# Turning half of the probability tiles by two DMAs and VectorE block transposes in two grouped attention loops

## The edit

Even tiles are no longer turned by TensorE. ScalarE writes their exponentials in another order of columns; the scaled tile goes to DRAM by one DMA and comes back by a second into PD, with 32-row blocks put in place; VectorE turns the 32x32 blocks from PD into the same two TP banks. That happens five steps after the scores, as the first thing VectorE does in the (odd) step; odd tiles are turned by TensorE three steps after theirs, in even steps. The product with the values moves from step 2p+5 to 2p+6, the output projection and the split of the values from step 4 to 5. WKVraw now shares its space with WKVl, and its next load waits for the projection that reads it. The issues of weight loads are interleaved with those of the moves.

```diff
 LAG = 3
+LAG_MOVED = 5
+VSTEP = 5
+
+def by_matmul(t):
+    return t % 2 == 1
...
-        s = 2 * p + LAG + 2
+        s = 2 * p + LAG_MOVED + 1
         late[s % NQT].append(("pv", p, -(s // NQT)))
...
-        late[LAG + 1].append(("wo", t, -1))
+        late[VSTEP].append(("wo", t, -1))
...
+        PD = r("PD", [P, 2, KEYS])
...
+        moved = nc.dram_tensor("moved", (4, 4, P, KEYS // 4), F32, kind="Internal").ap()
...
             def turn(g, t):
                 pe.wait_ge(s.pn, n + 1)
...
-                    wait(pe, s.t_lo, 2 * n - 1 + half)
+                    wait(pe, s.t_lo, 2 * n - 3 + half)
...
                     for u in plan.early[t]:
                         item(kind, u, g)
-                    lagged(kind, turn, g, t)
+                    lagged(kind, turn, g, t, LAG, by_matmul)
                     for u in plan.late[t]:
                         item(kind, u, g)
...
             def exps(g, t):
-                wait(act, s.t_done, 2 * n - 6)
+                dst = PR[:, t % 4, :]
+                if by_matmul(t):
+                    wait(act, s.t_done, n - 3)
+                else:
+                    wait(act, s.m_out, 8 * n - 16)
+                    src = src.rearrange("p (k b i) -> p k b i", b=4, i=32)
+                    dst = dst.rearrange("p (b k i) -> p k b i", b=4, i=32)
...
             def turned_hi(g, t):
...
+                    if by_matmul(t):
+                        act.wait_ge(s.t_done, n + half)
+                        if half == 0:
+                            wait(act, s.pv_done, 8 * g + p - 1)
+                    else:
+                        act.wait_ge(s.m_turned, n + 1 + half)
...
+            def moved_turned(g, t):
+                n = NQT * g + t
+                p = t // 2
+                v.wait_ge(s.m_in[p % 2], 16 * (4 * g + p // 2 + 1))
+                src = PD[:, p % 2, :].rearrange("p (c k i) -> p c k i", c=4, i=32)
+                for half, (lo, hi) in enumerate(((0, 4), (4, KT6))):
+                    v.wait_ge(s.t_lo, 2 * n + 1 + half)
+                    dst = TP[half][:, 0:(hi - lo) * P].rearrange("p (k j c) -> p c k j", c=4, j=32)
+                    v.transpose(dst, src[:, :, lo:hi, :]).then_inc(s.m_turned, 1)
...
             def body(kind, g):                      # VectorE
                 for t in range(NQT):
+                    lagged(kind, moved_turned, g, t, LAG_MOVED, by_moving)
                     if own:
                         maxes(g, t)
...
                         recip(g, t - 1)
                     for u in plan.early[t]:
                         item(kind, u, g)
-                    lagged(kind, turned_lo, g, t)
+                    lagged(kind, turned_lo, g, t, LAG, by_matmul)
+                    lagged(kind, turned_lo, g, t, LAG_MOVED, by_moving)
...
+            def move(g, t):                         # SyncE, for t in 0, 2, ..., 14
+                n = NQT * g + t
+                p = t // 2
+                sp_wait(sp, s.pn, n + 1)
+                sp.dma_start(moved[p % 4].rearrange("b q x -> q b x"),
+                             PR[:, t % 4, :].rearrange("q (b x) -> q b x", b=4)).then_inc(s.m_out, 16)
+                sp_wait(sp, s.m_out, 8 * n + 16)
+                sp_wait(sp, s.m_turned, n - 2)
+                sp.dma_start(PD[:, p % 2, :], moved[p % 4].rearrange("b (j c) x -> (b j) (c x)", c=4))\
+                    .then_inc(s.m_in[p % 2], 16)
```

More of the change, by code:

```diff
@@ L85, in __init__ @@
         self.t_done = sem("a_t_done")
+        self.m_out = sem("a_m_out")
+        self.m_in = [sem("a_m_in0"), sem("a_m_in1")]
+        self.m_turned = sem("a_m_turned")
         self.t_hi = sem("a_t_hi")
@@ L339, in build @@
         assert r.end >= IQ_END
-        WKVraw = r("WKVraw", [P, KC * 2 * HD])
         WKVh = r("WKVh", [P, KC, 2 * HD], F32R)
+        WKVraw = at("WKVraw", [P, KC * 2 * HD], F32, r.end)
         WKVl = r("WKVl", [P, KC, 2 * HD], F32R)
@@ L484, in build @@
         pool_waits = sem("pool_waits")
+        sp_waits = sem("sp_waits")
         ld_f = sem("ld_f")
@@ L492, in build @@
         gt_done = sem("gt_done")
-        g_ev = sem("g_ev")
-        g_mx = sem("g_mx")
         g_ex = sem("g_ex")
-        g_s = sem("g_s")
+        gates = sem("gates")
         z_done = sem("z_done")
@@ L733, in iterations, with lagged, by_moving @@
             body("epi", A.g0 + NKV)
[L735 to L740, removed]
+        def lagged(kind, step, g, t, lag, chosen):
+            q = (t - lag) % NQT
+            if not chosen(q):
+                return
+            if t >= lag and present(kind, 0):
+                step(g, q)
+            if t < lag and present(kind, -1):
+                step(g - 1, q)
+        def by_moving(t):
+            return not by_matmul(t)
         def values(A, g):
@@ L919, in exps @@
                 act.wait_ge(s.max_done, n + 1)
-                wait(act, s.t_done, 2 * n - 6)
                 src = SC[t % 2][:, :, :].rearrange("p b n -> p (b n)")[:, 0:KEYS]
+                dst = PR[:, t % 4, :]
[5 more added lines that the diff above has]
+                    dst = dst.rearrange("p (b k i) -> p k b i", b=4, i=32)
                 if A.normed:
                     h, qt = t // NT, t % NT
-                    act.activation(PR[:, t % 4, :], src, ACT.Exp, bias=nmx[:, t % 4:t % 4 + 1],
+                    act.activation(dst, src, ACT.Exp, bias=nmx[:, t % 4:t % 4 + 1],
                                    scale=qsc[:, h % 2, qt:qt + 1],
@@ L928, in exps @@
                 else:
-                    act.activation(PR[:, t % 4, :], src, ACT.Exp, bias=negm[:, t % 4:t % 4 + 1],
+                    act.activation(dst, src, ACT.Exp, bias=negm[:, t % 4:t % 4 + 1],
                                    accum_out=lsum[:, t % 4:t % 4 + 1]).then_inc(s.exp_done, 1)
@@ L935, in turned_hi @@
                 for half, (lo, hi) in enumerate(((0, 4), (4, KT6))):
-                    act.wait_ge(s.t_done, 2 * n + 1 + half)
-                    if t % 2 == 0 and half == 0:
-                        wait(act, s.pv_done, 8 * g + p - 1)
+                    if by_matmul(t):
[4 more added lines that the diff above has]
+                        act.wait_ge(s.m_turned, n + 1 + half)
                     act.activation(PTh[:, p % 2, lo:hi, (t % 2) * P:(t % 2 + 1) * P],
@@ L948, in body @@
                         item(kind, u, g)
-                    lagged(kind, turned_hi, g, t)
-                    if own and t == LAG + 1:
+                    lagged(kind, turned_hi, g, t, LAG, by_matmul)
+                    lagged(kind, turned_hi, g, t, LAG_MOVED, by_moving)
+                    if own and t == VSTEP:
                         wait(act, s.pv_done, 8 * g)
@@ L1048, in turned_lo @@
                 p = t // 2
+                first = 2 * (n - 1) if by_matmul(t) else 2 * n + 2
                 for half, (lo, hi) in enumerate(((0, 4), (4, KT6))):
-                    v.wait_ge(s.t_hi, 2 * n + 1 + half)
+                    v.wait_ge(s.t_hi, first + 1 + half)
                     c = slice((t % 2) * P, (t % 2 + 1) * P)
@@ L1210, in attn_pool, with sp_wait @@
             iterations(pool, A, body)
-        def attn_sp(sp, A):
[L1213 to L1227, removed]
+        def sp_wait(sp, sem, n):
+            if isinstance(n, int) and n <= 0:
+                return
+            sp.wait_ge(sem, n).then_inc(sp_waits, 1)
@@ new lines, in load_wq, with load_wo, load_wkv @@
+        def load_wq(sp, A, G, i):
+            sp_wait(sp, A.s.wq_split, REP * G + i - 1)
+            sp.dma_start(WQraw[:, i % 2, :], A.wq[bass.ds((REP * (G - A.g0) + i) * P, P), :])\
+                .then_inc(A.s.wq_raw[i % 2], 16)
+        def load_wo(sp, A, G, i):
+            sp_wait(sp, A.s.wo_split, REP * G + i - 1)
+            sp.dma_start(WOraw[:, i % 2, :], A.wo[bass.ds((REP * (G - A.g0) + i) * P, P), :])\
+                .then_inc(A.s.wo_raw[i % 2], 16)
+        def load_wkv(sp, A, G):
+            sp_wait(sp, A.s.wkv_split, G)
+            sp_wait(sp, A.o.kv_done, A.n_kv * (G - A.g0))
+            sp.dma_start(WKVraw[:, :], A.wkv[bass.ds((G - A.g0) * P, P), :]).then_inc(A.s.wkv_raw, 16)
@@ new lines, in enter4_sp, with leave4_sp, enter5_sp, leave5_sp @@
+        def enter4_sp(sp):
+            load_wkv(sp, A4, A4.g0)
+            for i in range(3):
+                load_wq(sp, A4, A4.g0, i)
+        def leave4_sp(sp):
+            sp.wait_ge(rot, 6 * NKV)
+            sp.dma_start(CTXraw[:, :, :, :], a["ctxT"]).then_inc(ld_ctxT, 16)
+            load_wkv(sp, A5, A5.g0)
+            for i in range(2):
+                load_wq(sp, A5, A5.g0, i)
+        def enter5_sp(sp):
+            load_wq(sp, A5, A5.g0, 2)
+        def leave5_sp(sp):
+            sp.wait_ge(shared.q_lo, 2 * REP * NKV)
+            for dst, src in ((W1raw, a["w1"]), (ARraw, a["ar"]), (BMraw, a["bm"])):
+                sp.dma_start(dst[:], src).then_inc(ld_f, 16)
@@ new lines, in build @@
+        A4.load_first, A5.load_first = enter4_sp, enter5_sp
```

(58 more changed lines are left out.)

## The computation

```python
x = x + _L1_attn_ref(_layernorm(x), ...)         # 512 cached keys + 256 own keys
x = x + _L1_xattn_ref(_layernorm(x), ctx, ...)   # 512 context keys + 256 own, RMS-normed q and k
# the core of each:
    probs = jax.nn.softmax(scores.astype(jnp.float32), axis=-1).astype(q.dtype)
    out = jnp.einsum('bhgqk,bhkd->bhgqd', probs, v)
    out = out.transpose(...).reshape(bsz, q_len, HEADS * HEAD_DIM)
    return out @ Wo
```

## Baseline

| | |
|---|---|
| time, median of 3 runs | 1663.18 us (1658.05 to 1664.43) |
| span of the profiled execution | 1661.1 us |
| time of the profiled execution's core, mean granted TensorE clock | 1661.1 us, 0.979 of full speed |
| TensorE matmul busy | 1562.7 us, 94% |
| VectorE / ScalarE / GpSimd busy | 1013.4 us, 61% / 802.7 us, 48% / 836.7 us, 50% |
| chain that ended last | PE 83%, DVE 10%, ACT 2%, issue 2%, POOL 2% |
| 1,536 identity matmuls (L861) | 210.2 us busy, from 312.0 to 1609.3 us; 9% of the chain |
| PTl subtractions (L1052), 512 | 259.3 us busy on VectorE |
| DMA | 68.61 MB, mean 41 GB/s |

### One profiled run, no edit

One profiled execution on the slowest core, in us unless ns is written; L12 is line 12 of the kernel. 1 busy time (PEld: TensorE's weight loads), 2 busy tenths in 40 slices (PEclk: granted clock), 3 DMA queues, 4 the chain that ended last, 5 costly groups with the idle time before them and its releaser, 6 DMA issues.

```text
span 1661.1 us, 30511 instructions
## 1 busy us (share of the span) xinstructions
PE 1562.7 (94%) x9968; PEld 1386.3 (83%) x9976; DVE 1013.4 (61%) x2152; ACT 802.7 (48%) x1805; POOL 836.7 (50%) x998
## 2 busy tenths in 40 slices
PE   6799698899999999999988999999999999999978
PEld 5556497799898998989878889989898989899875
DVE  6775886665656666566664555565656565555664
ACT  3565363554554545445442554444445454545451
POOL 4477262755554565545353644636364554445350
PEclk8899999999999999999999999999999999999998
DMA  3100253110120101101020010101010010101010
GB/s 145 45 1 1 86 175 107 35 49 26 44 57 6 57 25 44 38 25 44 7 102 20 26 39 20 46 13 51 6 38 25 19 38 25 38 19 32 8 42 26
DMA packets 28437, 68.61 MB, mean 41 GB/s; under 512 B 4402, under 2 KB 4786, under 8 KB 27858
## 3 DMA queue, kind: packets, MB, share of 16 engines
q1 hardware_dynamic: 28370, 67.76, 12.9%
HBM read 66.69 MB, written 1.05 MB: 41 GB/s over the span
## 4 chain that ended last, share of the span: by engine, by line
PE 83%; DVE 10%; ACT 2%; issue 2%; POOL 2%; DMA 0%; DVEq 0%; another core or an unknown queue 0%; POOLq 0%; ACTq 0%
PE bank L719 22%; PE bank L721 21%; PE bank L720 21%; PE bank L861 9%; PE bank L1734 3%; PE bank L1761 2%; PE bank L801 2%; POOL P L1375 1%; DVE PTl L1052 1%; PE bank L1623 1%; PE bank L1688 1%; DVE negm L1031 1%; PE bank L1670 1%; DVE KTl L1002 1%; PE bank L1685 1%
## 5 line engine op out<-in xcount | busy, mean ns | idle before, releaser
L1162 POOL TENSOR_SCALAR PR<-PR,lrec 128x768 f32<-128x768 f32 x256 | 236.1, 923 | 516.2 <-DVE lrec L1044 514.4
L940 ACT ACTIVATE PTh<-bank 128x512 fp32r<-128x512 f32 (+1 forms) x512 | 223.5, 489 | 356.7 <-PE bank L861 356.5
L1052 DVE TENSOR_TENSOR PTl<-bank,PTh 128x512 fp32r<-128x512 f32 (+1 forms) x512 | 259.3, 548 | 5.7 <-ACT PTh L940 2.4
L719 PE MATMUL bank<-PTh,Vh 128*128 128x256 f32 x768 | 229.6, 299 | 16.4 <-DVE PTl L1052 7.9
L861 PE MATMUL bank<-ident,PR 128*128 128x128 f32 x1536 | 210.2, 273 | 11.6 <-DVE PTl L1052 11.6
L721 PE MATMUL bank<-PTh,Vl 128*128 128x256 f32 x768 | 218.9, 285 | 0.0
L720 PE MATMUL bank<-PTl,Vh 128*128 128x256 f32 x768 | 218.7, 285 | 0.0
L861 PEld LDWEIGHTS bank<-ident,PR 128*128 128x128 f32 x1536 | 173.2, 140 | 16.6 <-issue 7.9
L719 PE MATMUL bank<-KTh,qTh 128*128 128x512 f32 (+1 forms) x512 | 178.2, 348 | 1.9 <-DVE KTl L1002 1.4
L720 PE MATMUL bank<-KTl,qTh 128*128 128x512 f32 (+1 forms) x512 | 174.0, 340 | 0.0
L721 PE MATMUL bank<-KTh,qTl 128*128 128x512 f32 (+1 forms) x512 | 172.9, 338 | 0.0
(11 more groups left out here) (259 smaller groups left out, 3860.7 us busy)
## 6 DMA issues: line engine op xcount, KB each, us to landing
WQraw<-in_wq SPq DMA_DIRECT2D x64, 256.0 KB, 2.6
WOraw<-in_wo SPq DMA_DIRECT2D x64, 256.0 KB, 2.7
WKVraw<-in_wkv SPq DMA_DIRECT2D x16, 512.0 KB, 4.1
GUraw<-in_gu SPq DMA_DIRECT2D x8, 896.0 KB, 4.9
WDraw<-in_wd SPq DMA_DIRECT2D x7, 512.0 KB, 3.3
C2raw<-in_ctx SPq DMA_DIRECT2D x1, 2048.0 KB, 10.5
Ksel<-in_kc SPq DMA_DIRECT2D x16, 128.0 KB, 2.4
Vsel<-in_vc SPq DMA_DIRECT2D x16, 128.0 KB, 2.5
```

What stands on the lines that cost most here:

```text
L719: pe.matmul(out, lh, rh, start=start and i == 0, stop=False)
L940: act.activation(PTh[:, p % 2, lo:hi, (t % 2) * P:(t % 2 + 1) * P], TP[half][:, 0:(hi - lo) * P].rearrange("p (k n) -> p k n", n=P), ACT.C ...
L1052: v.tensor_tensor(PTl[:, p % 2, lo:hi, c], TP[half][:, 0:(hi - lo) * P].rearrange("p (k n) -> p k n", n=P), PTh[:, p % 2, lo:hi, c].bitcas ...
L1162: pool.tensor_scalar(PR[:, t % 4, :], PR[:, t % 4, :], lrec[:, t % 4:t % 4 + 1], 1.0, ALU.mult, ALU.mult).then_inc(s.pn, 1)
```

## Expected

The prediction took TensorE, 94% busy, to bound both loops. From 1663 us it took 83 saved and added stalls of 71 (first loop) and 34 (second): 1685 us, range 1615 to 1745.

## Measured

The edit cost 4.6% of the run time.

| | before | after |
|---|---|---|
| time, median | 1663.0 us (1658.05 to 1664.43) | 1739.89 us (1735.48 to 1743.76) |
| ratio, 95% interval | | 1.0462 (1.0443 to 1.0481) |
| span of the profiled execution | 1661.1 us | 1741.9 us |
| TensorE busy, VectorE busy | 1562.7 us, 1013.4 us | 1525.3 us, 1119.0 us |
| identity matmuls of the loops: number, busy | 1,536, 210.2 us | 768, 118.3 us |

The lengths of the loops are differences of start times in the timelines. The kernel became 77 us slower: some 64 us in the two loops, 17 us at their ends (the profiled executions differ by 80.8).

The account below looks back on a forecast made before the run.

Parts of the forecast that it names:

- 83 us saved, 0.65 us a tile: On TensorE in both loops: 128 of 256 tiles lose six identity matmuls of 0.65 us a tile, at most 83 us.
- Transposes of about 1.0 us: On VectorE, between oTl's subtraction and the row maximum: block transposes add about 1.0 us, nearly all delaying the maximum and PTl.
- 105 us of stalls before identity matmuls: TensorE waiting for the moved tile's PTl, 1.8 us or 2.0 unless q, kv, wo hide it: 71 first loop, 34 second.
- The sum ended with these stalls: Whole kernel: 1663 - 83 + 71 + 34 = 1685 us, with no further terms.
- The moves arrive in time, and late ones would add: DMAs of moved tiles: five steps leave some 9 us after the scaling, a 256 KB load takes 2.6; late moves add time.
- The way to the other side: Block transposes run in VectorE's idle time before oTl's input or cost little, under half the stalls: 1625 us; faster 0.32.

## Afterwards

### Why the prediction got the direction and missed the size

The prediction was 1685 us, 22 us slower, made of 83 us saved on TensorE and 105 us of new stalls; the change measured 1739.89 us, 77 us slower.

The main cause is what the prediction named. VectorE's block transposes stand in its in-order list between the pv result's subtraction and the row maximum, ahead of the moved tile's PTl, and TensorE may not turn the next tile before that PTl is made. Its waits for PTl rose from 11.6 to 108.6 us. With nothing but the transposes put at the end of the step before, the kernel took 1672.36 us, a ratio of 1.0076 (1.0052 to 1.0101) to the kernel before; with PTl also put ahead of the maximum, and ScalarE's copy of the moved tile ahead of the keys' copy (all three orders changed), 1662.67 us, a ratio of 0.9998 (0.9984 to 1.0013). The same VectorE work and the same DMAs were done in both. So the order of the lists is shown to be worth the whole 77 us.

How the terms came out can be read from the distances between the starts of TensorE's matmuls. Usual in the loops before are 0.109 us for 128 columns, 0.120 for 256 and 0.227 for 512. What is longer is counted here as a stall in front of the next matmul; of a matmul begun at 1.2 GHz, what is longer up to 0.213 us (0.427 for 512 columns) is put to the clock. After less before, in us:

| | forecast | first loop | second loop | together |
|---|---|---|---|---|
| work of the identity matmuls | -83 | -40.55 | -40.55 | -81.1 |
| stalls before identity matmuls | +71 and +34 | +57.9 | +39.3 | +97.1 |
| stalls at the seams between groups, mostly for KTl | none | +18.6 | +16.4 | +34.9 |
| matmuls begun at 1.2 GHz | none | +1.2 | +17.2 | +18.4 |
| other stalls | none | -3.6 | -1.7 | -5.3 |
| the loops, first scores to last | +22 | +33.5 | +30.5 | +64.0 |
| between the loops and behind the second | none | | | +17.2 |

Point by point:

- *83 us saved, 0.65 us a tile.* Held where nothing else interferes: in the first loop, from the scores of step 11 to those of step 13, it is 6.97 us before and 6.34 us in the kernel with all three orders changed, 0.63 less. In the kernel after it is 7.84.
- *Transposes of about 1.0 us.* A tile took 1.04 us. The Trainium skill, VectorE: DVE Perf Modes, section "The three transpose paths", says that VectorE turns only 32x32 blocks, and its table has VectorE faster than TensorE on one 128x128 tile of bf16 (311 against 390 ns). Here, with fp32 and in a stream, it is the other way: 1.04 us for six 128x128 pieces on VectorE, 0.65 on TensorE.
- *105 us of stalls before identity matmuls.* Nearly right as a total (97 us by the distances), partly by luck: 58 us instead of 71 in the first loop, 39 instead of 34 in the second. An even step behind a bare odd one (scores and nothing else) was to stall for 1.8 us, 2.0 in the second loop; in the trace after, identity matmuls of the first loop start at 705.46 us, 2.48 us behind scores (702.98) that fill 1.05, so the stall is 1.43 us, of which TensorE's idle time is 1.28. And kv was to hide the stall, or to leave 0.3 us. In the first loop it leaves 0.82 (0.67 idle, at 712.69 us): the maximum can begin only when the odd scores are done, and it stands ahead of PTl with or without transposes. In the second loop kv hides it less: its result goes through ScalarE and through VectorE's sums of squares first, and the transposes wait behind those.

This is the chain that ended last, there (start us, us, what):
```profile
1071.16 0.61 ACT KVraw L920
...
1071.93 0.22 DVE sqk L1022
...
1072.40 0.58 issue
1072.98 0.42 DVE bank L1080
1073.40 0.84 DVE negm L1057
...
1074.55 0.60 DVE PTl L1089
...
1075.19 1.39 PE bank L878 x6
```
From the copy of the projected keys and values (KVraw) to the identity matmuls everything is one line of dependent work; TensorE worked through most of it, on scores and sums of squares, and then stood for 1.23 us.

- *The sum ended with these stalls.* This is the step that failed: three terms stood at nothing in it without a reason, the seams between groups (35 us), the lower clock (18 us in longer matmuls) and the ends of the loops (17 us). Together they are 70 us, where forecast and profiled executions differ by 59 (22 against 81); the other terms came out some 11 us lower. The largest comes of taking the pv product's new place as free. Before, an identity turn and a pv stood between the key transposes of step 15 and the next group's scores, and hid the making of KTl. Now, in the first loop, nothing does:
```profile
735.78 0.82 PE L834 MATMUL bank<-ident,KVraw 128*128 128x128 f32 x6
736.30 1.05 ACT L926 ACTIVATE KTh<-bank,wk 128x384 fp32r<-128x384 f32 x2 [1.00 <-PE bank L834]
736.63 0.92 DVE L1065 TENSOR_REDUCE negm<-bank 128x1 f32<-128x768 f32 x1
...
737.54 1.12 DVE L1028 SCALAR_TENSOR_TENSOR KTl<-bank,wk,KTh 128x384 fp32r<-128x384 f32 x2
...
738.79 0.49 PE L730 MATMUL bank<-KTh,qTh 128*128 128x512 f32 x1 [2.20 <-DVE KTl L1028]
```
The timeline after shows 2.2 us of idle TensorE at such a seam (in the second loop 1.9, where the sums of squares wait for KTl first), and the waits for KTl are 28.8 us in all, against 6.5. With only the product with the values and the output projection at their new places, and no tile moved, they rose to 16.3 us and the time by a ratio of 1.0040 (1.0027 to 1.0053).
- *The ends of the loops.* Not in the sum. From the last scores of the first loop to the first of the second it is 7.5 us longer, and behind the second loop 9.6 us. TensorE waits for PTl there for 21.0 us, against 11.0 before, 8.4 at the longest (most of these waits are part of the 108.6 us, none of the 97), and the mean clock is 0.87 and 0.80, against 0.94 and 0.87. The later places are not enough for it: with them and no tile moved, the two stretches took 54.9 and 58.3 us, less than the 59.8 and 61.9 before.
- *The clock.* Not in the sum. The stretches of the loops, before and then after (PE, PEld, DVE, ACT, POOL busy, granted clock, DMA):
```profile
908.00:1599.00 691.00, 674.73 (x4656) 623.57 (x4655) 399.64 (x981) 345.87 (x701) 348.05 (x421) 1.00 0.10 29
```
```profile
303.00:881.00 578.00, 509.02 (x3151) 450.41 (x3152) 383.22 (x770) 283.56 (x636) 293.52 (x320) 0.99 0.37 121
948.00:1670.00 722.00, 662.86 (x4283) 603.55 (x4284) 454.87 (x1106) 345.55 (x702) 346.17 (x422) 0.97 0.29 95
```
The second loop's mean falls from 1.00 to 0.97. By the length of the stretches this is 47.8 us at 1.2 instead of 2.4 GHz, against 6.8 before, mostly in stretches of 3.4 us. The six identity matmuls at 1075.19 above took 1.39 us, in such a stretch, instead of some 0.65. In the kernel with only the transposes earlier, equal groups took 90.2 us with a stretch of 3.4 us at the seam and 89.4 us to 89.5 without, so one costs some 0.75 us there. In the kernel after, part of the loss is taken back in the next wait: groups with two stretches took 95.4 to 95.5 us, one with one 95.0 and one with none but in its last 0.8 us 94.7, some 0.4 us for each. So not all of the 18 us of longer matmuls is lost time, and the clock is no main cause.
- *The moves arrive in time, and late ones would add.* They were not late: VectorE waited 0.8 us in all for a move, and without 126 of the 128 pairs of DMAs the kernel took 1732.71 us, a ratio of 1.0427 (1.0397 to 1.0457) against 1.0462 (1.0443 to 1.0481).
- *The way to the other side,* transposes in VectorE's idle time before the pv result comes, is what putting them at the end of the step before did: 1672.36 us, not 1625.

What stays open: how to get the 83 us that TensorE is spared. In the kernel with all three orders changed, the distances show where they went: 81 us less work in the loops, but 38 us more at the seams, 18 before output projections (for oTl), 12 before kv products of the second loop (for the bank that qTl frees) and 24 in matmuls begun at 1.2 GHz, and 13 between and behind the loops; 24 us of other stalls are gone. Taking these away was not tried.

### What to carry to other kernels

An operation added to an engine that is 61% busy is priced by its place in that engine's in-order list: write down what stands ahead of it and what waits behind it, and count the work that the bound engine still has in between. Put it where the engine idles, here ahead of the wait for the pv result, and go through the other engines' lists again after each edit, since one order mended can close a chain elsewhere. When a product is moved to make room, look at what it was hiding at its old place, the seams between groups above all.

### What the runs showed of the hardware

VectorE turned 128x768 fp32 from SBUF into PSUM by 32x32 blocks in 1.04 us, written at a stride of four elements. 384 KB went to DRAM in a median of 2.6 us and came back in 3.0 us. Beside 100 MB of such traffic the loads of 256 KB of WQ and WO landed in a median of 3.1 and 3.8 us, against 2.6 and 2.7 before and 2.7 and 2.9 in the changed kernel without the moves; the kernel's time with and without the moves did not differ beyond its intervals.

TensorE's granted clock fell to 1.2 GHz for 3.4 or 6.8 us behind single waits much shorter than that, but not behind each. At the seven seams of the first loop it fell, in the wait or just after it, behind none of the waits of 0.9 us (new places of the products alone, no tile moved, 1668.97 us) or 1.6 us (transposes earlier, 1672.36 us), behind one of seven of 2.2 us (the kernel after), four of seven of 2.4 us (all three orders changed, 1662.67 us) and all seven of 4.4 us (transposes and PTl earlier, ScalarE's list as it was, 1699.57 us). At the second loop's seams it was none of seven of 0.7 us, two of 1.3, six of 1.9, and all seven of 2.1 and of 4.1 us, in the same kernels in this order. In the kernel before, with waits of 0.5 to 0.7 us at these seams, the clock stayed at 2.4 GHz from the second group to the end of the second loop.
